# A graph-attention layer on one core: where ACT's copies and DVE's small operations stand in a step

## The chip, the cores and the metric

The kernel runs on one core of a Trainium2 chip. The metric is device time in microseconds of one execution; the time of a kernel is the median of its runs. Each profile is of one execution. Five engines work from queues of their own, in order, and wait for each other by semaphores: PE (TensorE, matrix products and transposes), DVE (VectorE), ACT (ScalarE), POOL (GpSimd, here the issuer of the indirect gathers) and SP (SyncE, here the issuer of the plain transfers).

## The reference, cut to what matters

```python
h = jnp.maximum(_layernorm(x, axis=-1), 0.0)            # x: 50000 x 128
# attention layer on h, 4 heads of 32; edges sorted by target node
hn = (h @ W_node.T).reshape(N, 4, 32)
e = (edge_attr @ W_edge.T).reshape(E, 4, 32)            # edge_attr: 50000 x 64
att = jnp.sum(jnp.concatenate([hn[src], hn[tgt], e], -1) * a, -1)
att = jnp.where(att > 0, att, 0.2 * att)
m = jnp.maximum(segment_max(att, tgt), 0.0)
ex = jnp.exp(att - m[tgt])
denom = segment_sum(ex, tgt) + (E - deg)[:, None] * jnp.exp(-m)
w = ex / denom[tgt]
return x + segment_sum(w[:, :, None] * hn[src], tgt).reshape(N, 128)
```

## The kernel before, in words

The edges are cut into 32 chains, and each chain into windows of 128 edges against 128 nodes. A unit is one window; a step takes four units (GU = 4), a round takes eight steps (GB = 8) and so one window of every chain, and there are 14 rounds and 112 steps. In a step the source rows are gathered (`xs`), the node rows are loaded in order (`xn`), and the sum over the edges of a node is a product with a 0/1 mask. In this document g0 to g7 are the eight steps of a round (`g = t % GB`), and "DVE's step t" or "PE's step t" is what that engine's queue holds for that t.

The work is a software pipeline written out by hand. Every engine runs its own `step(t)` for t = 0, 1, 2, ..., and within it the instructions for units of different ages: MULTIPLIED, HELD, WEIGHED, SUMMED, ADDED, STORED = 2, 3, 17, 18, 19, 20 are the steps by which each kind of work lies behind the newest one. Each engine's order is the order of the code; nothing else plans it.

POOL (`gather`, line 757): four indirect gathers a step into one of five buffers `xs`, and a buffer is free when ACT's source relu of five steps before is done. In step 2 of each round it also fetches the next windows (`fetch`, lines 744 and 747).

DVE (`step`, line 1141): in step t four `bn_stats` on the rows (two on `xs`, line 978, two on `xn`, line 984), the mask of targets `maskT` (line 991), the negative means `negmean` (line 998), then three operations of 128x512: the residual addition `o` for the units of step t-19 (`outputs`, line 1004, reads the one PSUM bank `p_out` that PE's sums fill), `mask` (line 1012) and `v` (line 1018, the weighted messages, for step t-17). Between these stand eight places `small(n)`, n = 0 to 7, in which the small 128x128 operations of the batch work of a whole round are dealt out: n = 0 to 3 behind each `bn_stats`, 4 behind `o`, 5 and 6 behind `mask`, 7 behind `v`. By step of the round: variances (g0, g1), `columns` of the next windows (g1, g2), `targets` (g2: `tgt` and its three bf16 parts, lines 1049 to 1062; it waits for PE's products of the round before), `segments` and the first `attention` operation (g3), the rest of `attention` (g4: `z_a`, line 1074, waits for PE's mask products `z3`; `z_l`, line 1081, lets PE transpose), `advance` (g4, g5), `maxima` (g5, g6: `mfwd`, line 1093, waits for PE's transpose `z_T`; `diff`, line 1106), `normalise` (g7: `sfwd`, line 1111, waits for ACT's exponential `ex`; then a reciprocal), and the next windows' `arrive` at the end of g7.

ACT (`step`, line 1256): in step t the relus of the four source tiles and of the four node tiles (`relu_rows`, lines 1240 and 1245; they wait for DVE's `negmean` of t), in g6 the two exponentials (lines 1252 and 1254), then four copies out of PSUM: `hs` (line 1266, step t-3), `efT` (line 1271, step t-1), `rsT` and `rnT` (lines 1274 and 1277, step t-1).

PE (`step`, line 1369): in step t `products` for t-2 (lines 1350 and 1354, use `efT` and `rnT`), `sums` for t-18 (line 1321; the bank `p_out` must have been read by the `o` of t-19, and `v` must be there), the node products `h` for t-2 (line 1331; they wait for the `efT` copy of t-1 and the `hs` copy of t-3), the edge transposes for t (line 1338), and the transposes of the relus of t (`p_src`, line 1361, and `p_node`, line 1366). In g0 a transpose of the weights and of the next windows stand ahead, in g3 the `z3` products (line 1394, 96 small bf16 ones), in g5 the transpose `z_T` (line 1401).

Of the kernel before, what the change touches and what calls it, by code (L numbers as in the profile page):

```python
# [330 lines left out]
def gat_layer(nc, x, src, dst, edge, w_node, w_edge, att, out):  # L331
# [52 lines left out]
    with ctx:  # L384
# [187 lines left out]
        def within(s):  # L572
            return 0 <= s < STEPS

        def wait(engine, semaphore, value):
            if value > 0:
                engine.wait_ge(semaphore, value)
# [192 lines left out]
        def _(dve):  # L770
# [370 lines left out]
            def step(t):  # L1141
# [7 lines left out]
                def small(n):  # L1149
# [7 lines left out]
                    if turning and g == 1 and n >= 4:  # L1157
                        columns(r, n - 4)
                    if closing and g == 2 and n < 5:
                        targets(c, n)  # L1160
                    if turning and g == 2 and 5 <= n < 7:
                        columns(r, n - 1)
                    if advancing and g == 2 and n == 7:
                        row_advance(r, 0)
# [4 lines left out]
                    if closing and g == 3 and n == 5:  # L1169
                        attention(c, 0)  # L1170
                    if closing and g == 4 and n < 3:
                        attention(c, n + 1)
                    if advancing and g == 4 and n >= 3:
                        advance(r, n - 3)
                    if advancing and g == 5 and n == 0:
                        advance(r, 5)
                    if closing and g == 5 and n >= 6:
# [26 lines left out]
                else:  # L1204
                    for n in range(4):
                        small(n)
                if within(t - ADDED):
                    outputs(t - ADDED)
                small(4)
                if within(t - WEIGHED):  # L1210
                    masks(t - WEIGHED)
                small(5)
                small(6)
# [11 lines left out]
        def _(act):  # L1225
# [9 lines left out]

            def relu_rows(s):
                act.wait_ge(means_ready, s + 1)
                wait(act, src_T, s - SH + 1)
                for i in range(GU):
                    last = nc.scalar.activation(rs[:, s % SH, i, :], xs[:, s % XS, i, :], ACT.Relu,  # L1240
                                                bias=negmean[:, s % SH, i // 2, 0, i % 2:i % 2 + 1])
                last.then_inc(src_relu, 1)
                wait(act, node_T, s - SH + 1)
                for i in range(GU):
                    last = nc.scalar.activation(rn[:, s % SH, i, :], xn[:, s % XN, i, :], ACT.Relu,  # L1245
                                                bias=negmean[:, s % SH, i // 2, 1, i % 2:i % 2 + 1])
                last.then_inc(node_relu, 1)
# [8 lines left out]
            def step(t):  # L1256
                if within(t):
                    relu_rows(t)
                if t % GB == 6 and 0 <= t // GB - 1 < ROUNDS:
                    exponentials(t // GB - 1)  # L1260
                s = t - HELD
# [6 lines left out]
                if within(s):  # L1268
# [7 lines left out]
                    wait(act, tgt_done, s - SH + 1)  # L1276
                    nc.scalar.copy(rnT[:, s % SH, :, :], p_node[:, :, :]).then_inc(node_T_sb, 1)  # L1277

            for t in range(STEPS + 2 * GB):
# [3 lines left out]
        def _(pe):  # L1283
# [85 lines left out]
            def step(t):  # L1369
# [17 lines left out]
                if g == 3 and 0 <= c < ROUNDS:  # L1387
# [8 lines left out]
                    last.then_inc(z3_done, 1)  # L1396
                if g == 5 and 0 <= c < ROUNDS:
                    pe.wait_ge(z_ready, c + 1)
                    if 2 <= r < LAST - 1:
                        pe.wait_ge(taken_read, r + 1)  # L1400
                    nc.tensor.transpose(pz_T[:, c % 2, :], z_l[:, :, :].rearrange("p u h -> p (u h)"), ident[:, :]).then_inc(z_T, 1)
                if within(t - MULTIPLIED):
                    products(t - MULTIPLIED)
                if within(t - SUMMED):
# [34 lines left out]
```

## Time and profile before

| | us |
|---|---|
| median of the runs shown (710.99, 713.88, 720.77) | 713.88 |
| the profiled execution, whole | 717.61 |
| its span, first to last instruction | 715.9 |
| PE busy in the span | 610.9 (85%) |
| DVE busy | 542.2 (76%) |
| ACT busy | 475.6 (66%) |
| POOL busy | 457.7 (64%) |

The profiled execution is 717.61 us with a span of 715.9 us, so 1.7 us lie around the span. Its mean granted TensorE clock is 0.900. Busy shares are means over a start of about 40 us, 112 steps and a tail without gathers; for what bounds the kernel one round in the middle is read on each engine's timeline, with the idle time that the trace shows ahead of an instruction in brackets.

### The profile page before, as it was taken

How to read it: one execution, taken by the hardware profiler on the slowest of the kernel's cores; microseconds unless marked ns; L12 is line 12 of the kernel's file. 1: busy time of each engine (PE TensorE's matmuls, PEld its weight loads, DVE VectorE, ACT ScalarE, POOL GpSimd, SP SyncE). 2: the span in 40 equal slices, each digit the busy share in tenths (PEclk: the TensorE clock that was granted, in tenths of full speed). 3: DMA queues.
4: the chain of work that ended last, by engine and by line, in shares of the span. 5: the costliest groups of instructions: out<-in, count | busy, mean ns of one | idle time of the engine just before them, and what ended most of it. 6: DMA issues, size and time to landing. Idle time of an engine off the chain costs nothing. (4 is left out here: it accounts for less than half of the span.)

```text
span 715.9 us, 19953 instructions
## 1 busy us (share of the span) xinstructions
PE 610.9 (85%) x5703; PEld 592.8 (83%) x5703; DVE 542.2 (76%) x1779; ACT 475.6 (66%) x1373; POOL 457.7 (64%) x488
## 2 busy tenths in 40 slices
PE   0148689899998998989989899998999989999964
PEld 0138589899998998989989899898998989999953
DVE  2334254658979789798897988979889797897997
ACT  0048476947877877777777777777787787796500
POOL 0477777776777776777767767777777777670000
PEclk9999857858999899998999989999899999998979
DMA  1377644756888778787777887878877788774233
GB/s 44 84 177 168 146 128 123 153 151 161 189 208 172 200 195 185 195 178 186 198 180 200 184 218 196 186 189 178 211 199 177 194 211 198 185 207 131 61 103 96
DMA packets 210240, 120.70 MB, mean 169 GB/s; under 512 B 79328, under 2 KB 195716, under 8 KB 210116
## 3 DMA queue, kind: packets, MB, share of 16 engines
q1 hardware_dynamic: 193986, 89.25, 47.6%
q0 software_dynamic: 15232, 29.85, 20.5%
q8 instruction: 46, 0.75, 0.4%
q14 instruction: 62, 0.51, 0.2%
q10 hardware_dynamic: 914, 0.33, 0.2%
HBM read 89.61 MB, written 29.95 MB: 167 GB/s over the span
## 5 line engine op out<-in xcount | busy, mean ns | idle before, releaser
L757 POOL DMA_INDIRECT xs<-in_x_dram,idx x448 | 431.3, 963 | 161.5 <-issue 153.5
L1240 ACT ACTIVATE rs<-xs,negmean 128x128 f32<-128x128 f32 x448 | 143.3, 392 | 178.4 <-DVE negmean L998 174.2
L1331 PE MATMUL p_h<-w_h,rsT 128*128 128x132 f32 x896 | 149.4, 319 | 40.1 <-ACT efT L1271 38.9
L1331 PEld LDWEIGHTS p_h<-w_h,rsT 128*128 128x128 f32 x896 | 132.7, 224 | 48.1 <-issue 48.1
L1245 ACT ACTIVATE rn<-xn,negmean 128x128 f32<-128x128 f32 x448 | 141.6, 388 | 0.0
L1321 PE MATMUL p_out<-v,mask 128*128 128x128 f32 x824 | 126.1, 300 | 3.6 <-DVE v L1018 3.6
L1354 PE MATMUL p_att<-w_tgt,rnT 128*128 128x4 f32 x896 | 124.0, 262 | 0.5 <-issue 0.5
L1354 PEld LDWEIGHTS p_att<-w_tgt,rnT 128*128 128x128 f32 x896 | 117.6, 204 | 0.5 <-issue 0.5
L1321 PEld LDWEIGHTS p_out<-v,mask 128*128 128x128 f32 x824 | 108.0, 204 | 4.7 <-issue 4.7
L978 DVE BATCH_NORM_STATS2 moments<-xs 128x6 f32<-128x256 f32 x224 | 92.1, 417 | 15.7 <-DMA xs<-in_x_dram,idx 15.5
L1004 DVE TENSOR_TENSOR o<-p_out,xn 128x512 f32<-128x512 f32 x103 | 70.2, 681 | 29.7 <-PE p_out L1321 29.0
L984 DVE BATCH_NORM_STATS2 moments<-xn 128x6 f32<-128x256 f32 x224 | 90.7, 416 | 0.0
L1361 PE MATMUL p_src<-ident,rs 128*128 128x128 f32 x448 | 79.3, 307 | 10.9 <-ACT rs L1240 10.9
L1266 ACT COPY hs<-p_h 128x528 f32<-128x528 f32 x112 | 65.2, 582 | 17.9 <-PE p_h L1331 14.2
L1012 DVE TENSOR_TENSOR mask<-p_z,rel_col 128x512 f32<-128x512 f32 x112 | 75.6, 675 | 0.0
L1366 PE MATMUL p_node<-ident,rn 128*128 128x128 f32 x448 | 75.3, 296 | 0.1
L1018 DVE TENSOR_TENSOR v<-hs,p_z 128x512 f32<-128x512 f32 x112 | 75.2, 672 | 0.2 <-issue 0.2
L1361 PEld LDWEIGHTS p_src<-ident,rs 128*128 128x128 f32 x448 | 63.4, 163 | 11.6 <-ACT rs L1240 11.3
L1277 ACT COPY rnT<-p_node 128x512 f32<-128x512 f32 x112 | 66.2, 591 | 0.8 <-PE p_node L1366 0.8
L1274 ACT COPY rsT<-p_src 128x512 f32<-128x512 f32 x112 | 65.6, 585 | 0.0
L1350 PEld LDWEIGHTS p_att<-w_edge,efT 128*128 128x128 f32 x448 | 63.6, 205 | 0.9
L1350 PE MATMUL p_att<-w_edge,efT 128*128 128x8 f32 x448 | 63.4, 250 | 0.0
(152 smaller groups left out, 614.2 us busy)
## 6 DMA issues: line engine op xcount, KB each, us to landing
xn<-in_x_dram SPq DMA_DIRECT2D x104, 256.0 KB
out_dram<-o SPq DMA_DIRECT2D x104, 256.0 KB
ef<-in_edge_attr_dram SPq DMA_DIRECT2D x448, 32.0 KB
rel_row<-relative_node_scratch SPq DMA_DIRECT2D x56, 256.0 KB, 4.8
xs<-in_x_dram,idx POOLq DMA_INDIRECT x448
xn<-in_x_dram SPq DMA_DIRECT2D x8, 176.0 KB
out_dram<-o SPq DMA_DIRECT2D x8, 176.0 KB
same_as_before_scratch<-same SPq DMA_DIRECT2D x14, 64.5 KB
```

Of the source, the lines that this page charges most:

```text
L757: gp.indirect_dma_start(out=xs[:, s % XS, i, :], out_offset=None, in_=x, in_offset=bass.IndirectOffsetOnAxis(ap=idx[:, r % 3, u:u + 1], ax ...
L978: nc.vector.bn_stats(moments[:, r % 2, q, 0, :, :].rearrange("p u m -> p (u m)"), xs[:, s % XS, i:i + 2, :].rearrange("p u d -> p d u")).t ...
L984: nc.vector.bn_stats(moments[:, r % 2, q, 1, :, :].rearrange("p u m -> p (u m)"), xn[:, s % XN, i:i + 2, :].rearrange("p u d -> p d u")).t ...
L1012: nc.vector.tensor_tensor(mask[:, s % SH, :, :], iota_ps.unsqueeze(1).broadcast_to([P, GU, P]), rel_col[:, r % 4, us].unsqueeze(2).broadca ...
L1240: last = nc.scalar.activation(rs[:, s % SH, i, :], xs[:, s % XS, i, :], ACT.Relu, bias=negmean[:, s % SH, i // 2, 0, i % 2:i % 2 + 1])
L1245: last = nc.scalar.activation(rn[:, s % SH, i, :], xn[:, s % XN, i, :], ACT.Relu, bias=negmean[:, s % SH, i // 2, 1, i % 2:i % 2 + 1])
L1321: last = nc.tensor.matmul(bank_of_sums(s)[:, i, :], mask[:, s % SH, i, :], v[:, s % SH, i, :], start=True, stop=True)
L1331: last = nc.tensor.matmul(ph[:, i // 2, i % 2, :], rsT[:, s % SH, i, :], w_h[:, :], start=True, stop=True)
L1350: last = nc.tensor.matmul(p_edge[:, r % 2, u:u + 2, :], efT[:, s % SH, q, :], w_edge2[:, :, :], start=True, stop=True)
L1354: last = nc.tensor.matmul(p_tgt[:, r % 2, u, :], rnT[:, s % SH, i, :], w_tgt[:, :], start=True, stop=True)
L1361: last = nc.tensor.transpose(p_src[:, i, :], rs[:, s % SH, i, :], ident[:, :])
L1366: last = nc.tensor.transpose(p_node[:, i, :], rn[:, s % SH, i, :], ident[:, :])
```

## The change

In ACT's step the four copies stand first, then the source relus, then the exponentials (in g6), then the node relus; the one function for both relus is cut in two. In DVE's step the residual addition `o` stands behind `small(4)` and `mask` instead of ahead of them. Of DVE's small operations, `targets` moves from places 0 to 4 of g2 to places 3 to 7, and two `columns` and one `row_advance` operations take its places 0 to 2; `attention` 1 to 3 move from places 0 to 2 of g4 to 3 to 5; `advance` moves one place back. On PE the transpose `z_T` moves from the front of g5 to g4, behind `products`. No instruction is added or removed, and no buffer changes.

```diff
--- before.py
+++ after.py
@@ -1156,11 +1156,11 @@
                         weight_columns(b - 2)
                     if turning and g == 1 and n >= 4:
                         columns(r, n - 4)
-                    if closing and g == 2 and n < 5:
-                        targets(c, n)
-                    if turning and g == 2 and 5 <= n < 7:
-                        columns(r, n - 1)
-                    if advancing and g == 2 and n == 7:
+                    if closing and g == 2 and n >= 3:
+                        targets(c, n - 3)
+                    if turning and g == 2 and n < 2:
+                        columns(r, n + 4)
+                    if advancing and g == 2 and n == 2:
                         row_advance(r, 0)
                     if closing and g == 3 and n < 2:
                         segments(c, n)
@@ -1168,12 +1168,12 @@
                         row_advance(r, n - 1)
                     if closing and g == 3 and n == 5:
                         attention(c, 0)
-                    if closing and g == 4 and n < 3:
-                        attention(c, n + 1)
-                    if advancing and g == 4 and n >= 3:
-                        advance(r, n - 3)
-                    if advancing and g == 5 and n == 0:
-                        advance(r, 5)
+                    if closing and g == 4 and 3 <= n < 6:
+                        attention(c, n - 2)
+                    if advancing and g == 4 and n >= 4:
+                        advance(r, n - 4)
+                    if advancing and g == 5 and n < 2:
+                        advance(r, n + 4)
                     if closing and g == 5 and n >= 6:
                         maxima(c, n - 6)
                     if closing and g == 6 and n < 2:
@@ -1204,11 +1204,11 @@
                 else:
                     for n in range(4):
                         small(n)
-                if within(t - ADDED):
-                    outputs(t - ADDED)
                 small(4)
                 if within(t - WEIGHED):
                     masks(t - WEIGHED)
+                if within(t - ADDED):
+                    outputs(t - ADDED)
                 small(5)
                 small(6)
                 if within(t - WEIGHED):
@@ -1233,13 +1233,15 @@
                 for h in range(H):
                     act.dma_start(att_col[h * HD:(h + 1) * HD, :], att[h].rearrange("(k j) -> j k", k=3)).then_inc(w_loaded, 16)
 
-            def relu_rows(s):
+            def relu_sources(s):
                 act.wait_ge(means_ready, s + 1)
                 wait(act, src_T, s - SH + 1)
                 for i in range(GU):
                     last = nc.scalar.activation(rs[:, s % SH, i, :], xs[:, s % XS, i, :], ACT.Relu,
                                                 bias=negmean[:, s % SH, i // 2, 0, i % 2:i % 2 + 1])
                 last.then_inc(src_relu, 1)
+
+            def relu_nodes(s):
                 wait(act, node_T, s - SH + 1)
                 for i in range(GU):
                     last = nc.scalar.activation(rn[:, s % SH, i, :], xn[:, s % XN, i, :], ACT.Relu,
@@ -1254,10 +1256,6 @@
                 nc.scalar.activation(ex[:, :], diff[:, :], ACT.Exp).then_inc(ex_ready, 1)
 
             def step(t):
-                if within(t):
-                    relu_rows(t)
-                if t % GB == 6 and 0 <= t // GB - 1 < ROUNDS:
-                    exponentials(t // GB - 1)
                 s = t - HELD
                 if within(s):
                     act.wait_ge(h_done, s + 1)
@@ -1275,6 +1273,12 @@
                     act.wait_ge(node_T, s + 1)
                     wait(act, tgt_done, s - SH + 1)
                     nc.scalar.copy(rnT[:, s % SH, :, :], p_node[:, :, :]).then_inc(node_T_sb, 1)
+                if within(t):
+                    relu_sources(t)
+                if t % GB == 6 and 0 <= t // GB - 1 < ROUNDS:
+                    exponentials(t // GB - 1)
+                if within(t):
+                    relu_nodes(t)
 
             for t in range(STEPS + 2 * GB):
                 step(t)
@@ -1394,13 +1398,13 @@
                             last = nc.tensor.matmul(p_z3[:, c % 2, u, :], maskT[:, (GB * c + u // GU) % MR, u % GU, :], tgt3[:, k, u, :],
                                                     start=k == 0, stop=k == 2)
                     last.then_inc(z3_done, 1)
-                if g == 5 and 0 <= c < ROUNDS:
+                if within(t - MULTIPLIED):
+                    products(t - MULTIPLIED)
+                if g == 4 and 0 <= c < ROUNDS:
                     pe.wait_ge(z_ready, c + 1)
                     if 2 <= r < LAST - 1:
                         pe.wait_ge(taken_read, r + 1)
                     nc.tensor.transpose(pz_T[:, c % 2, :], z_l[:, :, :].rearrange("p u h -> p (u h)"), ident[:, :]).then_inc(z_T, 1)
-                if within(t - MULTIPLIED):
-                    products(t - MULTIPLIED)
                 if within(t - SUMMED):
                     sums(t - SUMMED)
                 bank_of_h(t)
```

## Rows read from the trace of the kernel before

**Rows 1.** The waits: engine and line, what for, us in total, times, longest us

```profile
PE p_h L1331 <- ACT efT L1271: 38.9, 52, 2.8
DVE o L1004 <- PE p_out L1321: 29.0, 24, 2.4
DVE z_a L1074 <- issue: 26.9, 13, 6.8
...
DVE tgt L1049 <- PE p_att L1354: 18.3, 10, 5.8
...
DVE mfwd L1093 <- PE p_att L1401: 15.3, 13, 5.5
...
DVE sfwd L1111 <- ACT ex L1254: 12.9, 13, 2.6
```

**Rows 2.** Windows: one round; DVE steps g1 and g4; busy us, PEclk

```profile
403.74:448.12 44.38, 41.26 (x407) 40.20 (x407) 38.19 (x126) 33.58 (x99) 32.21 (x34) 0.92 0.83 198
408.40:412.84 4.44, 3.50 (x16) 3.53 (x17) 4.44 (x18) 3.80 (x12) 3.44 (x4) 0.62 0.73 153
423.36:430.62 7.26, 7.26 (x104) 7.26 (x101) 5.07 (x20) 5.10 (x15) 5.03 (x6) 0.76 0.75 219
```

**Rows 3.** DVE timeline, one round, sfwd to sfwd (start, us, instruction, idle before)

```profile
397.32 0.42 DVE L1111 TENSOR_TENSOR_SCAN sfwd<-flags,ex 128x128 f32<-128x128 f32 x1 [1.00 <-ACT ex L1254]
...
399.59 0.68 DVE L1004 TENSOR_TENSOR o<-p_out,xn 128x512 f32<-128x512 f32 x1
...
405.89 0.67 DVE L1004 TENSOR_TENSOR o<-p_out,xn 128x512 f32<-128x512 f32 x1
...
414.51 0.29 DVE L1049 TENSOR_TENSOR tgt<-p_att,rstd 128x128 f32<-128x128 f32 x1 [1.25 <-PE p_att L1354]
...
416.72 0.68 DVE L1004 TENSOR_TENSOR o<-p_out,xn 128x512 f32<-128x512 f32 x1
...
441.72 0.42 DVE L1111 TENSOR_TENSOR_SCAN sfwd<-flags,ex 128x128 f32<-128x128 f32 x1 [0.79 <-ACT ex L1254]
```

**Rows 4.** Timeline of ACT, step g0 of that round, and its second exponential

```profile
406.00 1.28 ACT L1240 ACTIVATE rs<-xs,negmean 128x128 f32<-128x128 f32 x4 [2.13 <-DVE negmean L998]
...
408.83 0.36 ACT L1271 COPY efT<-p_h 128x256 f32<-128x256 f32 x1
...
409.57 0.59 ACT L1277 COPY rnT<-p_node 128x512 f32<-128x512 f32 x1
...
441.38 0.30 ACT L1254 ACTIVATE ex<-diff 128x128 f32<-128x128 f32 x1
```

**Rows 5.** Timeline of PE, the same round

```profile
409.34 2.06 PE L1331 MATMUL p_h<-w_h,rsT 128*128 128x132 f32 x8 [1.26 <-ACT efT L1271]
...
422.49 2.56 PE L1394 MATMUL p_att<-tgt,maskT 128*128 128x4 bf16 x96
...
430.87 0.51 PE L1350 MATMUL p_att<-w_edge,efT 128*128 128x8 f32 x4
...
435.21 0.51 PE L1350 MATMUL p_att<-w_edge,efT 128*128 128x8 f32 x4
...
436.47 1.14 PE L1321 MATMUL p_out<-v,mask 128*128 128x128 f32 x8
```

**Rows 6.** Timeline of POOL at 405 us: two gathers

```profile
405.99 0.94 POOL L757 DMA_INDIRECT xs<-in_x_dram,idx  x1 [0.30 <-issue]
408.07 0.94 POOL L757 DMA_INDIRECT xs<-in_x_dram,idx  x1 [1.14 <-issue]
```

**Rows 7.** Groups by line on POOL: the window fetches (busy, mean ns, idle before)

```profile
L744 POOL DMA_INDIRECT src_win<-in_src_dram,first_i x14 | 12.6, 903 | 20.6 <-DVE node L888 16.6 <-issue 4.0
```

**Rows 8.** DVE timeline: start of the fourth round, end of the fourteenth

```profile
182.63 0.41 DVE L978 BATCH_NORM_STATS2 moments<-xs 128x6 f32<-128x256 f32 x1
...
668.10 0.20 DVE L1026 TENSOR_SCALAR var<-moments 128x64 f32<-128x64 f32 x1
```

**Rows 9.** Timeline of PE at 93 us, in the second round

```profile
93.19 2.10 PE L1331 MATMUL p_h<-w_h,rsT 128*128 128x132 f32 x8 [2.79 <-ACT efT L1271]
```

## Prediction, made before the changed kernel ran

> **What bounds the kernel now.** I read the page first: PE is busy 85% of the span, DVE 76%, no engine is full. A mean over the whole span does not say which wait costs, so I went on to the list of waits. Two kinds stand out. PE waits for ACT's `efT` copy in front of its `h` products (38.9 us in all), and DVE waits five times a round for PE or ACT: at `tgt`, `z_a`, `o`, `mfwd` and `sfwd`, together 102.4 us [rows 1]. Then the windows of one round in the middle: it takes 44.38 us, in which PE is busy 41.26 and DVE 38.19 [rows 2]. So DVE is idle 6.2 us of each round and PE 3.1. Neither is the bound by itself; the bound is a ring of waits through both. From the fourth round's start (182.63) to the end of the fourteenth (668.10) are 485.5 us, 11 rounds of 44.13 [rows 8]: the pattern repeats, and one round decides.
>
> The ring in that round: in g7 DVE does the heavy `normalise` and `arrive`, so its `negmean` of g0 is late. ACT's relu of g0 starts at 406.00 after 2.13 us of waiting, the copies come behind the relus (`efT` at 408.83) [rows 4], and PE's `h` starts at 409.34 after waiting 1.26 us for it [rows 5]. The eight products then take 2.06 us, where eight equal-sized `sums` products take 1.14 [rows 5]; the granted clock in that stretch is 0.62 of full [rows 2], part of it at the lower level of 1.2 GHz. A second slow stretch stands in each round behind `z3` (granted 0.76 [rows 2]). PE, now late, makes DVE wait at `tgt` (1.25 us [rows 3]) and at the next four places.
>
> A second limit lies close. A gather takes POOL 0.94 us and the next starts 0.30 later [rows 6]: 32 gathers a round are 39.8 us, and two window fetches at 0.90 and 0.30 [rows 7] make 42.2. The pause of 1.14 us [rows 6] says that POOL at times waits for a free buffer: it is not the bound, but under about 42 us a round it would be.
>
> **The change, part by part.** No instruction comes or goes, so only waits change.
>
> *ACT's copies first.* The `efT`, `hs`, `rsT` and `rnT` copies of step t need only PE's step t-1. Ahead of the relus they no longer hang on `negmean`, so PE's wait of 38.9 us should go almost entirely. What is late next: the relus of t now stand behind `rnT`, so behind the end of PE's step t-1. From there: `rnT` 0.6 us [rows 4], two times four relus at 1.2 (1.28 busy, overlapping [rows 4]), together 3.0, with about 0.15 for the semaphore (the `efT` copy ends at 409.19, `h` starts at 409.34 [rows 4, 5]). PE needs the node relu 3.8 us into its step, by a step of 4.25 (430.87 to 435.21 is 4.34 with `z_T` in it [rows 5]). So it is hidden, by 0.6 us. If that cover were gone it would cost the excess in each step. POOL's buffers are released by the source relus; they move by 1 to 3 us, and POOL is some steps ahead: nothing. The exponentials of g6 now also stand behind the end of PE's g5; this is not hidden (below).
>
> *The residual addition behind `mask`.* `o` is 0.7 to 0.8 us later in DVE's step (one `mask` of the same shape as `o`, 0.67 [rows 3], and a small operation). Where DVE waited for PE's sums, up to 0.8 of each wait goes. The price: PE's `sums` of t need the bank that `o` of t empties. When PE no longer lags, it waits there. From `o` in g7 (399.59) to `o` in g0 (405.89) DVE takes 6.30 us [rows 3]; PE's work between the same two `sums` is a step, 4.25, and the few small transposes of g0. So a new PE wait of at most 2.0 us appears in g0; I take 1.5, in place of the 1.26 that goes, and estimate half of it or less in g7 and g1.
>
> *`targets`, `attention`, `z_T`.* The first two ask three `bn_stats` and as many small operations later in the step; the transpose `z_T` comes one PE step less its products, 4.25 - 1.26 = 3.0 us, earlier [rows 5]. `tgt` then needs PE's g1 products, which are there; `z_a` and `mfwd` find `z3` and `z_T` done, or wait a few tenths. The last of the bf16 parts of `tgt` now ends DVE's g2, some 2 us behind `o`; now `z3` starts 5.8 us behind that `o` (416.72 to 422.49 [rows 3, 5]), so up to 3 us of PE's lag may go before PE waits. PE gets to `z_T` a step after `z3` (430.87 plus 1.26 [rows 5]), 7 us behind the end of `z3`, in which DVE has done `z_l`. SP's stores follow `o` by the same 0.8 us; output buffers are four deep. Nothing for these.
>
> *The sum.* In the new order I follow the latest input around one round. From `sfwd` in g7 (397.32) to `o` in g0 (405.89) is 8.57; with `o` itself 0.67, its shift 0.8 and 0.15 for the semaphore, 10.2 [rows 3]. Then PE: from the start of `sums` to the end of a step 3.0 (4.25 less the 1.26 from 435.21 to 436.47 [rows 5]), the steps g1 and g2 8.5, g3 8.4 from `z3` to the next step's first product (422.49 to 430.87, slow stretch included [rows 5]), g4 4.35, g5 4.25. Then ACT: 0.15, `rnT` 0.6, source relus 1.2, first exponential 0.2, and 0.34 from the second one's start (441.38) to `sfwd` (441.72) [rows 3, 4]: 2.5. Sum 41.2 if PE keeps full speed in g0. But then a later input is `o` in g2: 416.72 less 397.32 less the 1.25 wait that goes is 18.15, with 1.3 for `o` and its shift and 0.15, 19.6 [rows 3]; plus 3.0, 8.4, 4.35, 4.25, 2.5: **42.1**. If PE drops to half speed behind the new wait in g0, as it does now behind 1.26 us, the first way gains the price of such a stretch. That price from the one behind `z3`: 8.38 less `z3` 2.56 less a step 4.25, 1.6 [rows 5]: **42.8**; with the few tenths by which my semaphores are short, 43. DVE's remaining waits in it are `o` in g4 and g5 (0.7 to 1.6 and 0.9) and `sfwd`, which grows from 0.8 to 2.4.
>
> The row for g0 shows the half speed after 1.26 us of PE idling, and the new wait is no shorter. The Trainium skill (TensorE: Matmul & The Clock Gate, Part 1: The HAM clock gate) calls the throttled state the default, which activity releases; by it a PE that still idles 1.5 us in g0 keeps its slow stretch, which speaks for 43 against 42.1.
>
> I take between the two, nearer to the slow one: 43.0 in seven rounds of eleven, 42.1 in four. That is 7 x 1.1 + 4 x 2.0 = 15.7 us, which I round down to 13 since the ring has more joints than I followed. Ahead of the fourth round PE's wait for `efT` also goes: one of 2.79 us stands at 93.19 [rows 9], and the total of 38.9 less eleven times the 3.1 us of PE idle time [rows 1, 2] leaves 5. PE ran at half speed there and set the pace; I take 5, with 0 and 10 as ends. The tail after 668.10 is three large DVE operations a step and small ones in a row; I cost it at nothing, within 1 us either way.
>
> Together 18 us. The profiled execution (717.6: span 715.9 and 1.7 around it) would come to 699.6; the median of the runs is 3.7 lower, so 713.9 - 18 = **696**. A measurement of this kernel can tell about 2%, 14 us, from no change; the forecast lies only just beyond.
>
> **Rivals.**
> 1. *The waits only move.* PE idles in front of `sums` in g7 and g1 too; if that brings one more half-speed stretch a round, it is 43.0 + 1.6 = 44.6, 5 us lost over eleven rounds and 5 won before: 714, no change. For it: a single wait of 1.26 is enough now. Against: the waits of 0.4 and 0.8 are shorter.
> 2. *Slower.* The same place, the bank `p_out` between `o` and `sums`, with two further half-speed stretches a round: 46.2, 11 x 2.1 - 5 = 18 us more, 732. It decides from the second stretch on. For it: `o` is later in all 112 steps and every wait now hits PE. Against: PE lags DVE from g3 to g6, so no wait arises there.
> 3. *POOL binds.* If DVE's waits go altogether, the round would fall towards DVE's 38.2 [rows 2] and the gathers' 42.2 would decide, less what POOL is ahead, some 10 us in all: 11 x 1.9 + 10 + 5 = 36, 678. Against: the `sfwd` wait stays.
>
> **How the numbers follow.** Forecast (42 to 43.4 a round) 0.66, of which 0.53 beyond 2%; rival 1, 0.21; rival 2, 0.08; rival 3, 0.05. Faster by over 2%: 0.53 + 0.05 = 0.58; within 2%: 0.13 + 0.21 = 0.34; slower 0.08. The low end is 42.1 in all rounds and 7 before: 713.9 - 22 - 7 = 684; the high end is rival 1 with a little more: 716.
>
> **What would show it.** Right: PE's wait for `efT` under 5 us in all; a new PE wait for `o` in front of `sums` in g0, 1 to 1.5 us; `tgt`, `z_a` and `mfwd` waits nearly gone; the wait at `sfwd` above 2 us a round; a round of 42 to 43.4; two slow clock stretches a round, or only the one behind `z3` in a faster round. Wrong: a round above 44, or `sfwd` not waiting, or POOL's pauses gone and DVE waiting for `xs`.

## The result, and the profile after

The changed kernel takes 711.55 us (median of 8 runs, 704.19 to 715.45) against 714.54 for the kernel before on the same chip (8 runs): 3.0 us between the medians. The ratio is 0.9895, with a 95% interval of 0.9848 to 0.9942, which is some 7.5 us (4 to 11). The two differ because every time in this document is a median of all runs, while every ratio is taken over a kernel's fast runs alone, those within 1.5% of its fastest: here all eight of before and five of the eight of after. So 3 to 7.5 us were won, where 18 were forecast. The profiled execution takes 712.84 us, with a span of 711.0.

Where the 4.8 us between the two profiled executions went: the same two instructions as in [rows 8] now stand at

```profile
175.97 0.41 DVE L978 BATCH_NORM_STATS2 moments<-xs 128x6 f32<-128x256 f32 x1
...
662.45 0.20 DVE L1026 TENSOR_SCALAR var<-moments 128x64 f32<-128x64 f32 x1
```

The fourth round starts 6.7 us earlier (182.63 before). From there to the end of the fourteenth are 486.5 us, 44.2 a round, where [rows 8] gave 44.13. So the early rounds won all of it. The steady rounds, from which 13 us were to come, lost 1.0 us in all, and 0.9 us were lost behind 662.45.

The list of waits of after, beside [rows 1] (line numbers of this kernel: `h` is L1335, `sums` L1325, `sfwd` L1111, `o` L1004):

```profile
DVE o L1004 <- PE p_out L1325: 34.7, 23, 2.9
DVE sfwd L1111 <- ACT ex L1256: 31.3, 10, 7.8
...
PE p_out L1325 <- DVE o L1004: 22.4, 23, 3.3
...
DVE o L1004 <- DMA out_dram<-o: 11.3, 7, 4.3
```

PE's wait for `efT` (38.9 us) is gone from the list; the one at `tgt` (18.3) is down to 0.9, and `z_a` and `mfwd` keep a few us. Three came instead: PE waits for `o`, `sfwd` waits more than twice as long, and DVE waits for its own stores, which no row of before showed.

An early round of after, on DVE's timeline (start, us, instruction, idle before), beside [rows 3]:

```profile
257.57 0.49 DVE L1111 TENSOR_TENSOR_SCAN sfwd<-flags,ex 128x128 f32<-128x128 f32 x1 [2.69 <-ACT ex L1256]
...
267.13 0.67 DVE L1004 TENSOR_TENSOR o<-p_out,xn 128x512 f32<-128x512 f32 x1
...
272.21 0.68 DVE L1004 TENSOR_TENSOR o<-p_out,xn 128x512 f32<-128x512 f32 x1
...
275.26 0.26 DVE L1049 TENSOR_TENSOR tgt<-p_att,rstd 128x128 f32<-128x128 f32 x1
...
301.78 0.42 DVE L1111 TENSOR_TENSOR_SCAN sfwd<-flags,ex 128x128 f32<-128x128 f32 x1 [2.73 <-issue]
```

The same round on PE's timeline, beside [rows 5]:

```profile
261.68 1.16 PE L1325 MATMUL p_out<-v,mask 128*128 128x128 f32 x8 [1.03 <-DVE o L1004]
...
267.85 1.16 PE L1325 MATMUL p_out<-v,mask 128*128 128x128 f32 x8 [1.22 <-DVE o L1004]
268.85 1.07 PE L1335 MATMUL p_h<-w_h,rsT 128*128 128x132 f32 x8
...
272.94 1.58 PE L1325 MATMUL p_out<-v,mask 128*128 128x128 f32 x8 [0.70 <-DVE o L1004]
274.31 1.97 PE L1335 MATMUL p_h<-w_h,rsT 128*128 128x132 f32 x8
...
282.06 2.56 PE L1398 MATMUL p_att<-tgt,maskT 128*128 128x4 bf16 x96
...
286.79 1.60 PE L1335 MATMUL p_h<-w_h,rsT 128*128 128x132 f32 x8
```

PE waits for `o` in g7 (1.03 us), in g0 (1.22) and in g1 (0.70). The half-speed stretch stands no longer in g0 (`h` 1.07 us; granted clock 1.00 from 267.85 to 272.20) but in g1 (`h` 1.97; granted clock 0.60 from 272.90 to 277.20); the one behind `z3` stays (`h` 1.60).

At 93 us, where [rows 9] had PE wait 2.79 us, `h` now starts without a wait and at full speed:

```profile
93.48 1.15 PE L1335 MATMUL p_h<-w_h,rsT 128*128 128x132 f32 x8
```

ACT at the end of the round, beside [rows 4]: the relus and the exponentials stand behind `rnT`.

```profile
299.57 0.62 ACT L1275 COPY rnT<-p_node 128x512 f32<-128x512 f32 x1
300.05 1.30 ACT L1240 ACTIVATE rs<-xs,negmean 128x128 f32<-128x128 f32 x4
...
301.43 0.32 ACT L1256 ACTIVATE ex<-diff 128x128 f32<-128x128 f32 x1
```

Windows of three rounds of after (columns as in [rows 2]):

```profile
257.57:301.78 44.21, 41.22 (x410) 40.31 (x409) 37.95 (x126) 33.94 (x99) 32.68 (x35) 0.92 0.81 190
301.78:346.19 44.41, 42.29 (x410) 41.46 (x409) 37.87 (x126) 34.10 (x99) 32.62 (x35) 0.88 0.81 190
477.62:527.93 50.31, 45.06 (x417) 44.38 (x416) 37.93 (x126) 33.73 (x99) 32.35 (x35) 0.86 0.80 187
```

DVE has the same 37.9 us of work in all three, but the third takes 6 us longer. From `sfwd` to `sfwd` the rounds from 169.63 on take 43.8, 44.2, 44.2, 44.4 and 42.4 us, then 46.8, 42.2, 50.3, 44.5, 43.4 and 41.0. So the rounds are not alike any more, and one early round does not decide. What makes a late one long is seen in two `o`, the second in that round and the first four steps ahead of it on DVE, so in the same output buffer:

```profile
476.08 0.69 DVE L1004 TENSOR_TENSOR o<-p_out,xn 128x512 f32<-128x512 f32 x1
...
500.95 0.69 DVE L1004 TENSOR_TENSOR o<-p_out,xn 128x512 f32<-128x512 f32 x1 [4.35 <-DMA out_dram<-o]
```

The chain that ended last runs through that wait, as time, us, what:

```profile
493.53 0.27 SPq L706
494.05 6.80 DMA out_dram<-o
500.95 0.70 DVE o L1004
```

SP issued the store of the `o` that ended at 476.77 only at 494.05, 17.3 us behind it. What did SP do in that time? Its timeline (SPq is SP's issue queue):

```profile
478.20 1.31 SPq L625 DMA_DIRECT2D rel_row<-relative_node_scratch  x1
480.07 0.39 SPq L609 DMA_DIRECT2D xn<-in_x_dram  x1
481.06 1.91 SPq L618 DMA_DIRECT2D ef<-in_edge_attr_dram  x4
483.53 0.41 SPq L709 DMA_DIRECT2D out_dram<-o  x1
484.50 0.38 SPq L609 DMA_DIRECT2D xn<-in_x_dram  x1
485.48 1.93 SPq L618 DMA_DIRECT2D ef<-in_edge_attr_dram  x4
487.98 0.41 SPq L709 DMA_DIRECT2D out_dram<-o  x1
...
508.49 2.80 SPq L618 DMA_DIRECT2D ef<-in_edge_attr_dram  x4
```

It issued, one transfer behind the other, with no wait in brackets; the half microseconds between are its register loads (the chain shows them as pieces of 0.3 us, like L706 above). SP's own waits from 183 to 660 us are 6.0 us in all in after and 8.2 in the kernel before, whose longest groups are

```profile
SPq L635 <- DMA first_edge_scratch<-first_i: 4.9, 5, 1.5
SPq L709 <- DVE o L1004: 1.5, 1, 1.5
```

SP was thus full before the change too, which the page cannot say, as issuing does not count as busy. Its pace is read from a load that it issues once a round, `starts`, over eight rounds; before:

```profile
182.06 0.73 SPq L635 DMA_DIRECT2D starts<-first_edge_scratch  x1
...
545.28 0.73 SPq L635 DMA_DIRECT2D starts<-first_edge_scratch  x1
```

That is 45.4 us a round, slower than the ring's 44.2. In after:

```profile
175.30 0.73 SPq L635 DMA_DIRECT2D starts<-first_edge_scratch  x1
...
544.62 0.73 SPq L635 DMA_DIRECT2D starts<-first_edge_scratch  x1
```

46.2 us. SP falls behind DVE in both kernels, and loads ahead and buffers cover it. How far behind can be read store by store, from the end of an `o` to the issue of its store. In before this lag grows from 4.5 us (`o` that ended at 153.49) to 15.6 (at 544.35) and no `o` waits for a store. In after it grows from 4.4 us (147.01) to 15.7 already at 370.30, and to 19.4 at its most (492.89). Four steps of DVE are some 22 us, half a round; less the 6.8 us that the store above took to land, an estimate of what four output buffers cover is 15 us of lag. The kernel before just stayed at that edge. In after it was passed: the waits of `o` for stores all lie from 408 to 565 us.

The Trainium skill (Perfetto Trace Analysis, What "DMA-bound" means) lists as one way to be DMA-bound that the issuing engine's sequencer track is solid with DMA slices, which are descriptor generation and not data movement. This trace agrees in part: SP waits for others 6.0 us in 477, at a DMA share of 0.80 in the late round, but its transfer issues fill only some 240 of the 457 us from 183 to 640; the rest is register work and the short gaps around it.

### The profile page after: what moved, and what is told of

It reads as the page before. It is cut to its first block, busy times and chain, and to the rows that moved or that the text cites. A ratio compares the mean times of both kernels' runs of the same rounds, so it can differ in the third digit from the quotient of the medians.

```text
span 711.0 us, 19953 instructions
## 1 busy us (share of the span) xinstructions
PE 616.0 (87%) x5703; PEld 597.5 (84%) x5703; DVE 539.6 (76%) x1779; ACT 476.1 (67%) x1373; POOL 456.2 (64%) x488
## 3 DMA queue, kind: packets, MB, share of 16 engines
q1 hardware_dynamic: 193986, 89.25, 48.9%
## 4 chain that ended last, share of the span: by engine, by line
PE 46%; DVE 18%; issue 11%; SPq 9%; DMA 8%; ACT 4%; POOL 3%; DVEq 0%; POOLq 0%; ACTq 0%
PE p_h L1335 9%; PE p_out L1325 9%; PE p_att L1358 8%; PE p_att L1398 5%; PE p_src L1365 4%; PE p_node L1370 4%; DVE o L1004 4%; SPq L618 3%; PE p_att L1354 3%; POOL xs L757 3%; PE p_h L1342 2%; DMA out_dram<-o 2%; ACT rs L1240 2%; DVE moments L984 2%; DMA hs<-in_dst_dram 2%
## 5 line engine op out<-in xcount | busy, mean ns | idle before, releaser
L1240 ACT ACTIVATE rs<-xs,negmean 128x128 f32<-128x128 f32 x448 | 145.0, 413 | 51.1 <-DVE negmean L998 50.5
L1264 ACT COPY hs<-p_h 128x528 f32<-128x528 f32 x112 | 67.0, 598 | 134.3 <-PE p_h L1335 119.1
L1325 PE MATMUL p_out<-v,mask 128*128 128x128 f32 x824 | 129.7, 306 | 29.3 <-DVE o L1004 22.4
L1335 PE MATMUL p_h<-w_h,rsT 128*128 128x132 f32 x896 | 145.7, 315 | 0.0
L1325 PEld LDWEIGHTS p_out<-v,mask 128*128 128x128 f32 x824 | 112.0, 211 | 33.1 <-DVE o L1004 27.3
L1335 PEld LDWEIGHTS p_h<-w_h,rsT 128*128 128x128 f32 x896 | 133.2, 225 | 0.0
L1358 PE MATMUL p_att<-w_tgt,rnT 128*128 128x4 f32 x896 | 126.7, 265 | 0.0
L1358 PEld LDWEIGHTS p_att<-w_tgt,rnT 128*128 128x128 f32 x896 | 120.5, 209 | 0.0
L978 DVE BATCH_NORM_STATS2 moments<-xs 128x6 f32<-128x256 f32 x224 | 91.7, 418 | 27.8 <-DMA xs<-in_x_dram,idx 27.8
L1004 DVE TENSOR_TENSOR o<-p_out,xn 128x512 f32<-128x512 f32 x103 | 70.2, 681 | 47.1 <-PE p_out L1325 34.7
L984 DVE BATCH_NORM_STATS2 moments<-xn 128x6 f32<-128x256 f32 x224 | 89.1, 415 | 1.4 <-DMA xn<-in_x_dram 1.2
L1275 ACT COPY rnT<-p_node 128x512 f32<-128x512 f32 x112 | 68.3, 610 | 4.5 <-PE p_node L1370 4.2
L1370 PEld LDWEIGHTS p_node<-ident,rn 128*128 128x128 f32 x448 | 59.4, 157 | 8.2 <-ACT rn L1247 8.0
```

The lines of the kernel that those rows point to most:

```text
L978: nc.vector.bn_stats(moments[:, r % 2, q, 0, :, :].rearrange("p u m -> p (u m)"), xs[:, s % XS, i:i + 2, :].rearrange("p u d -> p d u")).t ...
L984: nc.vector.bn_stats(moments[:, r % 2, q, 1, :, :].rearrange("p u m -> p (u m)"), xn[:, s % XN, i:i + 2, :].rearrange("p u d -> p d u")).t ...
L1004: nc.vector.tensor_tensor(o[:, s % OR, :, :], bank_of_sums(s)[:, :, :], xn[:, s % XN, :, :], ALU.add).then_inc(out_ready, 1)
L1325: last = nc.tensor.matmul(bank_of_sums(s)[:, i, :], mask[:, s % SH, i, :], v[:, s % SH, i, :], start=True, stop=True)
L1335: last = nc.tensor.matmul(ph[:, i // 2, i % 2, :], rsT[:, s % SH, i, :], w_h[:, :], start=True, stop=True)
L1358: last = nc.tensor.matmul(p_tgt[:, r % 2, u, :], rnT[:, s % SH, i, :], w_tgt[:, :], start=True, stop=True)
```

## The experiments

Two theories from the profile after. *SP*: the ring did become shorter, but SP's issue queue holds the round at some 44 us. *Ring*: the new waits (PE for `o`, the half-speed stretch in g1, `sfwd` for the exponentials) give back what went. Ratios are to the kernel before on the same chip, with 95% intervals; the changed kernel stands at 0.9895 [0.9848, 0.9942]. The runs stand on several chips, so kernels are compared by their ratios, or by their distance from the kernel before on their own chip. The diffs are cut to the lines that matter.

**The parts of the change.** Kernel before, with one part alone: ACT's order (first), `o` behind `mask` (second), the moves of `targets`, `attention`, `advance` and `z_T` (third). Fourth: the changed kernel with `o` ahead of `mask` again:

```diff
+                if within(t - ADDED):
+                    outputs(t - ADDED)
                 small(4)
                 if within(t - WEIGHED):
                     masks(t - WEIGHED)
-                if within(t - ADDED):
-                    outputs(t - ADDED)
```

> Of the change only ACT's order: the copies ahead of the relus. Theory A (the gain lies in rounds one and two and comes from the copies alone; the steady round is set by a ring in which the copies matter little): the ratio is about that of the whole change, 0.99, with the start about 6 us shorter and the steady round at 44 us. Theory B (each part gives some): ratio nearer 1, and the other parts make up the rest.

704.4 us, 0.9858 [0.9812, 0.9904].

> Of the change only the residual addition behind the mask operation. Theory A: within 0.3% of before, since PE lags DVE in the kernel before and the addition then waits less by what it stands later. Theory C (the later addition is what costs the expected gain, since the sums wait for it): 0.5% slower or more.

715.0 us, 1.0000 [0.9964, 1.0036].

> Of the change only the moves of the batch work: targets, attention, advance and the transpose z_T. Theory A: the waits at tgt, z_a and mfwd (60 us in the profile of before) go, but the time falls by 2 us at most, because PE's half-speed stretches and the wait at sfwd take their place. Theory D (these waits were on the path): 10 us or more faster.

710.0 us, 0.9895 [0.9837, 0.9953].

> The changed kernel with the residual addition ahead of the mask operation again. In the profile after, the ring of a steady round runs from sfwd over the addition in g1 to PE's sums, and a half-speed stretch follows the waits for the addition. Theory C: with the addition 0.7 us earlier those waits shrink from 1.2 and 0.7 us to 0.5 and 0, so the stretch goes in most rounds and a round takes 42 to 43 us: 10 to 20 us faster than the changed kernel. Theory A: the shift moves only 0.7 us a round at most, 8 us, and the stretches stay.

709.1 us, 0.9926 [0.9888, 0.9964].

`o` alone does nothing. ACT's order alone, the batch moves alone, both together and all three together each come to about 1% under before, and their intervals overlap: the gains do not add. (By the medians against the 713.7 us of before on that chip, ACT's order alone won most, 9.3 us; the batch moves 3.7, both together 4.6.) Either each part takes the same wait away, or something else stops all of them at the same place. The trace of ACT's order alone speaks for the second: from 170.04 on its rounds take 42.0, 43.3, 42.0, 43.2, 42.1 and 43.4 us, and then 48.9, 45.6 and 48.3, with waits of `o` for its stores, all from 402 us on:

```profile
DVE o L1004 <- DMA out_dram<-o: 14.7, 8, 4.0
```

**The ring's new waits, one by one.** In the changed kernel: the exponentials ahead of ACT's copies of g6; six output buffers in place of four; 10, 6 and 8 extra identity transposes on PE in g0, g1 and g7, as soon as the copies out of their place in PSUM are done, in the time in which PE waits for `o`, so that it idles less there (added work, used by nothing); and the products of `h` ahead of `sums`.

```diff
 # exponentials first
             def step(t):
+                if t % GB == 6 and 0 <= t // GB - 1 < ROUNDS:
+                    exponentials(t // GB - 1)
                 s = t - HELD
 # six output buffers
-XS, XN, HR, MR, OR, ER, SH, RB, NL = 5, 24, 16, 16, 4, 5, 3, 3, 8
+XS, XN, HR, MR, OR, ER, SH, RB, NL = 5, 24, 16, 16, 6, 5, 3, 3, 8
 # PE filled, ahead of sums
+                    if within(t) and t >= 19 and g in (0, 1, 7):
+                        wait(pe, h_sb, t - MULTIPLIED)
+                        wait(pe, edge_T_sb, t)
+                        for i in range({0: 10, 1: 6, 7: 8}[g]):
+                            nc.tensor.transpose(p_h[:, 0, 0:P], ident[:, :], ident[:, :])
 # h ahead of sums
+                bank_of_h(t)
                 if within(t - SUMMED):
                     sums(t - SUMMED)
-                bank_of_h(t)
```

> The changed kernel with ACT's two exponentials at the head of its step g6, ahead of the copies. Ring theory: the round is set by the chain PE end of g5, rnT, source relus, exponentials, sfwd in g7, and on; the wait of 2.7 us at sfwd goes, the ring then closes over the addition in g5 and the round falls from 44.2 to about 41.5 to 42.5: 15 to 25 us faster than the changed kernel. Rival (the end of the round is set by PE's own work with its half-speed stretches, 41 to 42 us busy, or by the stores): less than 5 us.

713.2 us, 0.9885 [0.9827, 0.9943]. The wait at `sfwd` fell from 31.3 us to 2.7, and the waits of `o` for its stores grew from 11.3 to

```profile
DVE o L1004 <- DMA out_dram<-o: 31.7, 17, 4.7
```

> The changed kernel with six output buffers in place of four. The profile after shows 11.3 us of waits of the addition for the stores of four steps before, in seven places. Store theory: these waits are the reason for the rounds of 46.9 and 50.3 us; without them the median falls by 5 to 10 us. Rival (they only stand in for PE's lateness): no change, the waits at sfwd and for PE take their place.

711.8 us, 0.9925 [0.9888, 0.9962]. The waits for stores are gone, and DVE waits for the next thing that SP issues, the node rows, instead:

```profile
DVE moments L984 <- DMA xn<-in_x_dram: 40.8, 23, 3.6
```

> The changed kernel with 10, 6 and 8 extra transposes of the identity on PE in g0, g1 and g7, just ahead of the sums that wait there, into a part of PSUM that has been read; some 0.11 us each. Clock theory: PE no longer idles there, the half-speed stretch of g0 and g1 goes, a round falls from 44.2 to about 42.5 although PE does more: 10 to 20 us faster. Rival (the stretch does not come from these waits): no change or slower by the added work, up to 2 us a round.

710.7 us, 0.9924 [0.9892, 0.9957]. PE's waits for `o` fell from 22.4 us to 4.5, the mean granted clock rose from 0.882 to 0.910, and the time stayed.

> The changed kernel with PE's node products and edge transposes ahead of its sums in every step. Ring theory: PE has 1.2 us of work to do while the addition of the step comes, so the waits of 1.2, 0.7 and 1.0 us for it go, and with them the half-speed stretch; sums come 1.2 us later, which lengthens the additions' waits in g4 and g5 but shortens the wait at sfwd as much: the round falls to about 42 to 42.5, 15 to 25 us faster. Rival (later sums make the addition wait in more steps): no gain or slower.

710.7 us, 0.9865 [0.9796, 0.9935].

None of the four differs from the changed kernel by more than the intervals. In the first two runs it shows why: take a wait from the ring and it comes back as a wait for a transfer that SP issued late; give the transfers more buffers and the wait moves to the next transfer. That the ring alone holds this kernel falls with that. Whether the ring would count with SP out of the way these four cannot say.

**SP relieved.** The `rel_row` loads, one each second step, go from SP's queue to ACT's, with the same waits, in the changed kernel and in the kernel before; then, in the changed kernel, one issue for the four edge loads of a step (the first unit's rows four times over, same bytes; the edge features of the other three units are left out), and edge loads of 32 rows in place of 128 from the sixth step on (the other rows are left out; the issues are as many).

```diff
 # rel_row on ACT: taken from SP's step
-                    if s % 2 == 0 and s > 2:
-                        load_rows(s)
 # and put at the end of ACT's
                 step(t)
+                if within(t + AHEAD) and (t + AHEAD) % 2 == 0 and t + AHEAD > 2:
+                    load_rows(t + AHEAD)
 # one edge issue
-                for u in range(GU):
-                    at = sp.snap(start_registers[u], min_val=0, max_val=E - P)
-                    sp.dma_start(ef[:, s % ER, u, :], edge[bass.ds(at, P), :])...
+                at = sp.snap(start_registers[0], min_val=0, max_val=E - P)
+                sp.dma_start(ef[:, s % ER, :, :], edge[bass.ds(at, P), :].unsqueeze(1).broadcast_to([P, GU, K]))...
 # a quarter of the edge rows
+                    some = P if s < ER else 32
-                    sp.dma_start(ef[:, s % ER, u, :], edge[bass.ds(at, P), :])...
+                    sp.dma_start(ef[0:some, s % ER, u, :], edge[bass.ds(at, some), :])...
```

> The changed kernel with the loads of rel_row (one in two steps, 256 KB) issued by ACT in place of SP. SP theory: between 183 and 660 us SP waits for nothing but 6 us, so its issuing (some 42.6 us a round, more where a transfer's issue is held up) is what keeps the round at 44 us, and gains elsewhere only eat its lead; without the rel_row issues it is 4 to 5 us a round shorter, and the round falls to 42 to 43: 10 to 20 us faster than the changed kernel. Ring theory (DVE, PE and ACT set the round): no change, or slower by what ACT issues, 0.5 us in two steps. Transfer theory (the transfers themselves are full): no change, the other issues are held up longer.

700.6 us, 0.9782 [0.9733, 0.9832]. SP now waits for others, and `sfwd` and `o` are the ring's waits again (SP's waits from 164 to 642 us; then the list of waits):

```profile
SPq L615 <- PE p_h L1350: 24.5, 17, 3.1
SPq L707 <- DVE o L1002: 10.1, 3, 3.9
```

```profile
DVE sfwd L1109 <- ACT ex L1254: 31.6, 12, 2.7
DVE o L1002 <- PE p_out L1333: 31.3, 25, 2.1
```

The second and the thirteenth `sfwd` stand at 164.31 and 642.09: 43.4 us a round, against 44.3 in the changed kernel (169.63 to 656.89). The lag of the stores behind `o` stays under 5.7 us from 183 to 600 us, and no `o` waits for one.

> The kernel before with the loads of rel_row issued by ACT. If SP alone set its round: 10 us or more faster. If the ring of DVE, ACT and PE set it at 44.4 with SP just behind: within 0.5% of before.

714.9 us, 0.9991 [0.9963, 1.0018]: the same relief, nothing won, though here too the lag of the stores went, from 15.6 us at most to 6.7. In the kernel before, the ring of 44.3 us bound by itself, with SP just behind it. Between these two runs, both with SP relieved and on one chip, the change is worth 14.3 us (714.9 against 700.6).

> The changed kernel with the four edge loads of a step as one, of the same bytes and shape in SBUF: all four units read the first unit's edges, so the edge features of three units are left out. SP theory: 1.5 us of 4.9 us of issuing a step go, SP is no longer near the bound, and the round falls to the ring's 42.4 to 43.5: 10 to 20 us faster than the changed kernel. Transfer theory: the same bytes, so no change.

699.5 us, 0.9783 [0.9734, 0.9832]. SP's waits rose to over 140 us, the round is 43.4.

> The changed kernel with the four edge loads of a step still four, but of 32 rows in place of 128 (from the sixth step on): the rest of the edge features is left out, 96 KB of about 1050 KB a step less. SP theory: as many issues, so the gain is only the time by which issues are held up, under 5 us. Transfer theory: 9% fewer bytes in a full queue, 10 us or more faster.

702.2 us, 0.9803 [0.9751, 0.9854]; five of its seven runs lie from 699 to 703, two at 710 and 712. By the median, fewer rows in as many issues help about as much as fewer issues, which speaks for a part of SP's time being hold-up behind the transfers and not the issuing by itself. Its trace does not show that: it is of the execution at 710 us, and there the edge issues are held up as much as in the changed kernel (some 17 us beyond their median in both, from 183 to 640 us).

**The ring and the floor, with SP relieved.** All with `rel_row` on ACT: the changed kernel with exponentials first, with that and `h` first, with ACT's order alone, with `h` first alone, with `o` ahead of `mask`, and ACT's order alone with exponentials first.

> The changed kernel with both: the exponentials at the head of ACT's g6, and the loads of rel_row issued by ACT. With SP out of the way the ring decides (43.4 us a round in the run with the loads on ACT alone, sfwd waiting 2.7 us in each): without that wait it closes over the addition in g5, 41 to 42.4 us a round, the lower end held up by POOL's 42.2: 10 to 15 us faster than with the loads on ACT alone, some 688. Rival (SP or the transfers still bind): about 700, the rounds behind 400 us at 44 and more.

689.1 us, 0.9666 [0.9625, 0.9707].

> The same with PE's node products also ahead of its sums. If PE's waits for the addition and the half-speed stretch behind them are what is left of the ring: another 5 us or so faster, up to POOL's 42.2 a round, some 683 to 688. Rival: no difference to the run without, since POOL or SP decides.

689.4 us, 0.9655 [0.9621, 0.9688].

> Of the change only ACT's order, with the loads of rel_row issued by ACT. If ACT's order alone takes the ring down and SP then holds it: as fast as the whole change with those loads on ACT (700) or a little faster, 695 to 700. If the moves of the batch work are needed once SP is free: 3 us or more slower than that run.

692.0 us, 0.9693 [0.9657, 0.9728].

> The changed kernel with the loads of rel_row issued by ACT and PE's node products ahead of its sums, the exponentials as in the changed kernel. Ring theory with the half-speed stretch behind the waits for the addition as its part: these waits and the stretch go, the round falls from 43.4 to about 42.3, 690. Rival: no change, about 700.

693.8 us, 0.9703 [0.9658, 0.9748].

> The changed kernel with the residual addition ahead of the mask again and the loads of rel_row issued by ACT. With SP free, ACT's order alone gives 692 and the whole change 701. If the later addition is what costs the difference (PE's sums wait for it in g0 and g1 and the half-speed stretch stands behind that wait): 690 to 694. If the moves of the batch work cost it: about 700.

692.6 us, 0.9680 [0.9636, 0.9724].

> ACT's order alone, the exponentials at the head of g6 and the loads of rel_row on ACT: neither the addition nor the batch work moved. If POOL's gathers are now the bound (in the run of exponentials first with the loads on ACT, POOL never pauses longer than the usual 0.3 us): no faster than that run, 687 to 690. If the addition's place still costs: 682 to 686.

690.6 us, 0.9655 [0.9608, 0.9703].

Now the ring's waits count. Against the changed kernel with `rel_row` on ACT (0.9782 [0.9733, 0.9832]), the exponentials first are worth 8 us by the ratios and 11 by the medians, `o` back ahead of `mask` 7 or 9, both clear of the intervals; `h` first 6 or 7, where the intervals still overlap. So with SP out of the way, the part of the change that puts `o` behind `mask` loses. ACT's order alone does more than the whole change (692.0 without the other two parts). All versions with the exponentials first end at 689 to 691. In the first of them, POOL's line in the list of waits reads

```profile
POOL xs L755 <- issue: 135.0, 443, 0.3
```

443 pauses and none longer than 0.3 us, where after had up to 5.6: gathers and window fetches run one behind the other from 26.69 to 626.80 us, 43.0 us a round of 34. DVE does not wait for the gathers behind 183 us, but from 183 to 640 it waits for the window fetches that stand behind them in POOL's queue, which neither after nor the run with `rel_row` alone shows:

```profile
DVE src_winf L774 <- DMA src_win<-in_src_dram,first_i: 10.2, 4, 3.7
DVE rel L780 <- DMA dst_win<-padded_dst_scratch,first_i: 9.0, 6, 2.9
```

So POOL is at its limit there and holds DVE through the fetches; no run relieved POOL, so that it alone sets the 689 us is not shown. The run with `o` back ahead of `mask` has no pause over 0.3 us either, so its gain may be cut short by POOL too. The best versions, 3.3 to 3.5% under before and not told apart by their intervals, are the three with the exponentials first; the first of them is the changed kernel with `rel_row` on ACT and nothing left out.

## Why the prediction was off

- *PE's wait for `efT` goes*: it left the list (38.9 us before). Right.
- *A new PE wait for `o`*: forecast 1.5 us in g0 and half of it or less in g7 and g1; 1.22 in g0, 0.70 in g1 and 1.03 in g7 were read. Right but for g7.
- *Half speed behind the wait in g0, in seven rounds of eleven*: in the round read PE kept full speed there (granted clock 1.00) and dropped behind the wait in g1 (0.60). The stretch came, in another place than forecast.
- *`tgt`, `z_a`, `mfwd` nearly gone, `sfwd` 2.4 us*: 2.7 at `sfwd`. Right.
- *The way from `sfwd` to `sums` in g0*: 10.2 forecast, 10.28 measured (257.57 to 267.85). Right.
- *Early rounds 5 us*: 6.7. The size is near, partly by luck: the 5 came from taking PE's whole idle time (3.1 us a round) off the waits for `efT`, while 9.5 us of these waits lay ahead of 183 us by the trace. That not all of the 9.5 was won fits a limit on POOL: up to 180 us POOL now never pauses longer than 0.3 us, and DVE's waits for gathered rows rose from 15.5 to 27.8.
- *The tail at nothing, within 1 us*: 0.9 lost. Right.
- *The steady round at 42.1 to 43*: this step failed, and with it 13 of the 18 us. It failed in two terms. The larger one is "SP's stores follow `o` by the same 0.8 us; output buffers are four deep. Nothing for these." The stores followed `o` by up to 19 us, SP took 46.2 us a round, and from some 390 us on the waits went to whatever SP issues. With SP relieved the round is 43.4 in place of 44.3, 10 us over eleven rounds. I had read SP from the page, where its queue has no busy time, and not from its own timeline.
- The smaller term is the ring itself, and in it the price of `o` behind `mask`. The sum went over `o` of g0 or g2; it goes over `o` of g1. From `sfwd` to `sums` in g1 are 15.4 us (257.57 to 272.94), one PE step of 4.25 and 0.8 more than to those in g0. From there to `z3` (282.06) are 9.1, where 7.25 would be a PE step and the rest of one: the half-speed stretch (`h` 1.97 against 1.07) lies on the path uncovered. From `z3` to the next `sfwd` are 19.7, where the sum had 19.5. Together 44.2, which is what the early rounds take although SP does not yet hold them; the slow way of the sum had 42.8. Over all with SP relieved it is 43.4, where the prediction's mix of seven at 43.0 and four at 42.1 gives 42.7: 8 us. With `o` back ahead of `mask` besides, the same eleven rounds take 42.4 us each.
- *The second limit, POOL's 42.2*: it was read from gathers of 0.94 us; their mean is 0.96, and without a pause a round took POOL 43.0. So the four rounds forecast at 42.1 lay under it.
- *Rivals*. The first, that the waits only move, named the outcome (a round of 44, 714 us) and the place, `o` and the bank `p_out`, which is the smaller term. But PE filled in just those places left the time where it was, so as the cause of this result it falls: SP held the kernel as well. The second did not come. The third, POOL as a bound, shows in the first 180 us, and otherwise only with SP relieved.

With SP relieved the change as made brings 13.7 us (700.6 against 714.3 on that chip), near the 18 of the forecast; but the forecast was for SP as it stands.

Open: why SP's round grew from 45.4 to 46.2 us with the same issues. Most of it lies in the edge loads: from 183 to 640 us their issues took 6 us longer in after than in before, at the same median of 0.33 us, because single ones are held up (one took 2.06 us in the chain at 382 us). Which resource holds them up was not told apart. Not run either: the batch moves alone with SP relieved.

## What to carry to other kernels

An engine that only issues transfers can be the bound at no busy time at all: take its waits over the steady rounds (6 of 477 us meant full here) and compare its pace with the ring's, before a change to the ring is costed. Where each part of a change, alone, brings the same as all together, look for a second bound just behind the first, and relieve it in both kernels: here that won 8 us by the ratios and 11 by the medians after the change, and nothing before it. The Trainium skill (Perfetto Trace Analysis, DMA Optimizations) says that spreading transfers over the engines that can issue them may help when issuing is the bottleneck; moving one load in two steps from SP to ACT bore that out in the changed kernel (0.9782 in place of 0.9895), and in the kernel before, where the ring bound, it did nothing (0.9991).

## What the hardware showed that I had not expected

- An engine that issues and does nothing else can be full: four edge loads of 32 KB took SP 1.91 us, up to 2.80 when held up, and around the other transfers lie some 0.5 us of register work each; 45 to 46 us a round in all.
- A store of 256 KB landed 6.8 us behind its issue (494.05 to 500.85), so by the estimate above four output buffers covered some 15 us of lateness, where the four steps by themselves are 22.
- PE kept full speed behind a wait of 1.22 us in g0 (granted clock 1.00) and ran at half speed behind one of 0.70 in g1 (granted clock 0.60), so the length of the last wait alone does not tell which follows. A busier PE (mean clock 0.910 in place of 0.882) was worth nothing while SP bound.
